# First attention: half of the second quarter's low part computed by GpSimd from a 32-bit copy, and a new order of work on four engines

**Profile.** The page is one execution under the profiler, slowest core; times in us unless marked ns, Lnnn a source line. Parts: engine busy times, 40 slices in busy tenths (PEclk is TensorE's granted clock), DMA queues, the critical chain, the costliest instruction groups (busy, mean ns, idle before and its releaser), DMA issues. The chain is left out here.

```text
span 2172.1 us, 82958 instructions
## 1 busy us (share of the span) xinstructions
PE 2031.3 (94%) x28380; PEld 1567.1 (72%) x28380; DVE 1903.7 (88%) x4323; ACT 1573.5 (72%) x3516; POOL 1571.2 (72%) x1456
## 2 busy tenths in 40 slices
PE   3899999976999999999999799999999967999999
PEld 2788888863666666666665689999999944666666
DVE  5799999987888888988988789999999968888888
ACT  3788888876555655556555578888888756888887
POOL 1577676743666666666666799999999933888887
PEclk9899999988999999999999899999999977999999
DMA  5100000002422223222220355555555520000000
GB/s 166 28 6 6 6 6 7 6 3 64 111 85 86 78 82 87 82 79 89 79 77 29 63 81 90 83 90 83 90 83 90 83 59 1 15 10 14 10 14 15
DMA packets 476443, 121.41 MB, mean 56 GB/s; under 512 B 431879, under 2 KB 446855, under 8 KB 475604
## 3 DMA queue, kind: packets, MB, share of 16 engines
q1 hardware_dynamic: 476084, 120.41, 25.1%
q10 hardware_dynamic: 288, 0.07, 0.0%
HBM read 106.51 MB, written 13.89 MB: 55 GB/s over the span
## 5 line engine op out<-in xcount | busy, mean ns | idle before, releaser
L1242 POOL TENSOR_TENSOR f_low<-f_hidden,f_high 128x512 f16<-128x512 f32 x336 | 442.2, 1321 | 217.3 <-ACT f_high L1174 215.4
L1200 DVE TENSOR_TENSOR f_hidden<-f_hidden,f_share 128x512 f32<-128x512 f32 x336 | 374.2, 1114 | 0.0
L1389 POOL TENSOR_TENSOR f_low<-f_hidden,f_high 128x512 f16<-128x512 f32 x256 | 296.4, 1159 | 74.3 <-ACT f_high L1332 74.3
L1180 ACT ACTIVATE f_act_out<-f_gate 128x512 f32<-128x512 f32 x336 | 200.3, 596 | 192.8 <-PE f_gate L1144 192.8
L1223 DVE SCALAR_TENSOR_TENSOR f_hidden<-f_up,f_act_out 128x512 f32<-128x512 f32 x336 | 229.6, 683 | 82.6 <-PE f_up L1144 50.7
L1174 ACT ACTIVATE f_high<-f_hidden 128x512 f16<-128x512 f32 x336 | 210.5, 627 | 72.8 <-DVE f_hidden L1200 71.6
L1154 PE MATMUL f_y<-w_high,f_high 128*128 128x128 f16 x1344 | 242.4, 219 | 2.2 <-POOL f_low L1242 2.2
L1790 POOL TENSOR_TENSOR a_q_head_high<-a_q_t_high,a_head_mask 128x2048 f16<-128x2048 f16 x64 | 233.0, 3640 | 14.9 <-DVE a_value L1877 7.4
L1154 PE MATMUL f_y<-w_low,f_high 128*128 128x128 f16 x1344 | 242.4, 219 | 0.0
L1154 PE MATMUL f_y<-w_high,f_low 128*128 128x128 f16 x1344 | 242.4, 219 | 0.0
L1790 POOL TENSOR_TENSOR a_q_head_low<-a_q_t_low,a_head_mask 128x2048 f16<-128x2048 f16 x64 | 233.1, 3642 | 0.0
(11 more groups left out here) (279 smaller groups left out, 8165.8 us busy)
## 6 DMA issues: line engine op xcount, KB each, us to landing
f_share<-expert_shares SPq DMA_DIRECT2D x128, 256.0 KB, 3.2
a_q_pos<-queries SPq DMA_DIRECT2D x64, 512.0 KB
f_share<-expert_shares SPq DMA_DIRECT2D x128, 128.0 KB, 3.0
relative_values<-a_rel_all SPq DMA_DIRECT2D x512, 8.0 KB
x_all<-in_x SPq DMA_DIRECT2D x4, 1024.0 KB, 8.0
f_share<-expert_shares SPq DMA_DIRECT2D x128, 32.0 KB, 1.8
queries<-a_q_parts SPq DMA_DIRECT2D x64, 64.0 KB, 3.2
a_rel<-relative_values SPq DMA_DIRECT2D x64, 64.0 KB, 2.1
```

The lines of the kernel that those rows point to most:

```text
L1180: nc.scalar.activation(act_out[m % RING][:, :], gate_ps[m % BANKS][:, :], ACT.Silu, scale=1.0 / WSCALE).then_inc(act_ready, 1)
L1200: nc.vector.tensor_tensor(hidden[r][:, :], hidden[r][:, :], share[k][:, :, :].rearrange("p t q -> p (t q)"), ALU.mult).then_inc(scaled, 1)
L1242: nc.gpsimd.tensor_tensor(low[r][:, :], hidden[r][:, :], high[r][:, :], ALU.subtract).then_inc(low_ready, 1)
L1389: nc.gpsimd.tensor_tensor(low[k][:, :], hidden[k][:, :], high[k][:, :], ALU.subtract).then_inc(low_ready, 1)
```

**Old kernel.**

- time, median of 3 runs: 2180.55 us (2179.08 to 2180.61)
- the profiled execution's own time: 2174.02 us
- its span: 2172.1 us
- PE busy in the span: 2031.3 us, 94%
- DVE busy: 1903.7 us, 88%
- ACT busy: 1573.5 us, 72%
- POOL busy: 1571.2 us, 72%

**Computes.**

```python
def _feature_map(x, fm_w, fm_b):
    z = jnp.einsum('nshd,ed->nshe', x, fm_w) + fm_b
    return jnp.concatenate([jnp.exp(z), jnp.exp(-z)], axis=-1)
v, k, q = (_feature_map(x, fm_w, fm_b) for x in (v, k, q))      # 16 heads of 8, features of 16
scores = jnp.einsum('nqhd,nkhd->nhqk', q, k) / jnp.sqrt(jnp.float32(EMBED))
attn = jax.nn.softmax(scores, axis=-1)
out = jnp.einsum('nhql,nlhd->nqhd', attn, v)
out = out.reshape(N, S, HEADS * EXP_DIM)
return out @ fc_w.T + fc_b
...
x = x + jnp.tanh(g_xattn[0]) * _L0_xattn_ref(ctx_1024, ctx_1024, _layernorm(x, axis=-1), ...)
```

**Modification.** ACT copies columns 256 to 511 (two of four heads) of the turned second quarter (u = 1) from PSUM to a new 32-bit tile `prob_1`; POOL subtracts the high part from it and writes this half of the low part. DVE's subtraction for this quarter covers only the first 256 columns. The turn of the bank waits for nothing new by name: DVE's half waits for ACT's copy, and the turn behind it waits for DVE. The mix of quarter 1 waits for POOL's half also. On all four engines the order of work in a slot is new: PE runs the mix of quarter 2 one slot later and starts the scores of quarters 0 and 1 at the end of the slot ahead, turns and mixes alternate, and POOL makes the key features of a batch in its two halves, apart, with the low part of quarter 3 a slot later. The pipeline is unrolled from slot -3 to slot B + 3 on all four.

```diff
@@ -199,7 +199,7 @@
         top = [sb(f"top{k}", [P, HQ]) for k in range(4)]
         prob = [sb(f"prob{k}", [P, HQ, KC]) for k in range(4)]
...
-        prob_3 = sb("prob_3", [KC, HQ, P])
+        prob_3, prob_1 = sb("prob_3", [KC, HQ, P]), sb("prob_1", [KC, HQ // 2, P])
         rden = [sb(f"rden{p}", [P, NH]) for p in range(2)]
...
+        prob_1_half, prob_1_low = sem("prob_1_half"), sem("prob_1_low")
         mixed_by_quarter, rden_ready, mixed_ready = sem("mixed_by_quarter"), sem("rden_ready"), sem("mixed_ready")
         mixed_turned, mixed_copied = sem("mixed_turned"), sem("mixed_copied")
         y_ready, x_biased, x_ready = sem("y_ready"), sem("x_biased"), sem("x_ready")
 
         SCALE = float(D) ** -0.5
-        LO, HI, LAST = 4, B - 4, B + 3
+        FIRST, LO, HI, LAST = -3, 4, B - 4, B + 4
         WEIGHTS = [(w_rep, io["fm_w"]), (w_sign, io["fm_sign"]), (b_rep, io["fm_b"]), (b_sign, io["row_sign"]),
                    (head_mask, io["head_mask"]), (fc_b, io["fc_b"])]
 
@@ -309,6 +310,8 @@
                             pe.wait_ge(prob_3_low, n + 1)
                         else:
                             pe.wait_ge(prob_low, 3 * n + u + 1)
+                        if u == 1:
+                            pe.wait_ge(prob_1_low, n + 1)
                         if u == 0:
                             pe.wait_ge(value_low, n + 1)
                             wait(pe, mixed_ready, n - 1)
@@ -340,23 +343,23 @@
 
                 def slot(n, p):
                     o = 1 - p
+                    prep_turn(n + 1, o)
+                    mix(n - 2, p, 2)
+                    turn(n - 1, 2)
                     mix(n - 2, p, 3)
-                    scores(n, p, 0)
-                    prep_turn(n + 1, o)
+                    prep_z(n + 1, o)
+                    turn(n - 1, 3)
+                    scores(n, p, 1)
                     fin_turn(n - 3, o)
-                    turn(n - 1, 2)
-                    turn(n - 1, 3)
-                    prep_z(n + 1, o)
-                    fin_project(n - 3, o)
-                    scores(n, p, 1)
                     mix(n - 1, o, 0)
+                    prep_value(n, p)
                     turn(n, 0)
-                    prep_value(n, p)
                     mix(n - 1, o, 1)
                     turn(n, 1)
-                    mix(n - 1, o, 2)
-
-                slots(pe, -2, LO, HI, LAST, slot)
+                    fin_project(n - 3, o)
+                    scores(n + 1, o, 0)
+
+                slots(pe, FIRST, LO, HI, LAST, slot)
 
             @block.scalar
             def _(act):
@@ -400,6 +403,14 @@
                                              trans_ps[1][0:KC, :].rearrange("k (h q) -> k h q", h=HQ),
                                              ACT.Copy).then_inc(prob_3_whole, 1)
 
+                def half_prob(n):
+                    if inside(n, 0, B):
+                        act.wait_ge(prob_ready, 4 * n + 2)
+                        wait(act, prob_1_low, n)
+                        nc.scalar.activation(prob_1[:, :, :],
+                                             trans_ps[1][0:KC, 2 * P:4 * P].rearrange("k (h q) -> k h q", h=HQ // 2),
+                                             ACT.Copy).then_inc(prob_1_half, 1)
+
                 def copy_mixed(n, p):
                     if inside(n, 0, B):
                         act.wait_ge(mixed_turned, n + 1)
@@ -415,23 +426,24 @@
 
                 def slot(n, p):
                     o = 1 - p
+                    high_value(n - 1, o)
+                    high_prob(n - 1, 0)
+                    exp(n - 1, 2)
+                    high_prob(n - 1, 1)
+                    half_prob(n - 1)
                     exp(n - 1, 3)
                     copy_xn(n + 1, o)
                     normalize(n + 3, o)
-                    copy_mixed(n - 3, o)
                     high_prob(n - 1, 2)
                     exp(n, 0)
+                    features(n + 1, o)
+                    exp(n, 1)
                     whole_prob(n - 1)
                     high_prob(n - 1, 3)
-                    features(n + 1, o)
-                    exp(n, 1)
-                    high_value(n, p)
-                    high_prob(n, 0)
-                    high_prob(n, 1)
-                    exp(n, 2)
+                    copy_mixed(n - 3, o)
 
                 act.wait_ge(weights_ready, 6)
-                slots(act, -3, LO, HI, LAST, slot)
+                slots(act, FIRST, LO, HI, LAST, slot)
 
             @block.gpsimd
             def _(pool):
@@ -446,14 +458,20 @@
                         nc.gpsimd.tensor_tensor(prob_t[3][1][:, :, :], prob_3[:, :, :], prob_t[3][0][:, :, :],
                                                 ALU.subtract).then_inc(prob_3_low, 1)
 
-                def mask_keys(n, p):
+                def low_half(n):
+                    if inside(n, 0, B):
+                        pool.wait_ge(prob_1_half, n + 1)
+                        pool.wait_ge(prob_high, 4 * n + 2)
+                        nc.gpsimd.tensor_tensor(prob_t[1][1][:, 2:4, :], prob_1[:, :, :], prob_t[1][0][:, 2:4, :],
+                                                ALU.subtract).then_inc(prob_1_low, 1)
+
+                def mask_keys(n, p, c):
                     if inside(n, 0, B):
                         pool.wait_ge(feat_ready, n + 1)
                         wait(pool, score_ready, 4 * n - 4)
-                        for c in range(2):
-                            nc.gpsimd.tensor_tensor(
-                                kfeat[p][:, c, :, :], feat[p][:, c, P:P + KC].unsqueeze(1).broadcast_to([P, HQ, KC]),
-                                own_mask[:, :].unsqueeze(2).broadcast_to([P, HQ, KC]), ALU.mult).then_inc(kfeat_ready, 1)
+                        nc.gpsimd.tensor_tensor(
+                            kfeat[p][:, c, :, :], feat[p][:, c, P:P + KC].unsqueeze(1).broadcast_to([P, HQ, KC]),
+                            own_mask[:, :].unsqueeze(2).broadcast_to([P, HQ, KC]), ALU.mult).then_inc(kfeat_ready, 1)
 
                 def high_context(n, p):
                     if inside(n, 0, B):
@@ -472,13 +490,15 @@
                                                 ALU.add).then_inc(x_biased, 1)
 
                 def slot(n, p):
-                    low_prob(n - 1)
-                    mask_keys(n + 1, 1 - p)
+                    low_half(n - 2)
+                    mask_keys(n, p, 0)
                     high_context(n + 1, 1 - p)
                     low_context(n + 1, 1 - p)
                     if not isinstance(n, int):
                         split_weights(n - LO)
-                    add_bias(n)
+                    mask_keys(n, p, 1)
+                    low_prob(n - 2)
+                    add_bias(n - 1)
 
                 def split_weights(g):
                     t32, high, low = (t[:, g, :] for t in split)
@@ -492,7 +512,7 @@
 
                 nc.gpsimd.memset(wscale[:, :], WSCALE).then_inc(weights_ready, 1)
                 pool.wait_ge(weights_ready, 6)
-                slots(pool, -1, LO, HI, LAST, slot)
+                slots(pool, FIRST, LO, HI, LAST, slot)
 
             @block.vector
             def _(dve):
@@ -526,8 +546,12 @@
                 def low_prob(n, u):
                     if inside(n, 0, B):
                         dve.wait_ge(prob_high, 4 * n + u + 1)
-                        own = [t[:, :, :].rearrange("k h q -> k (h q)") for t in prob_t[u]]
-                        nc.vector.tensor_tensor(own[1], trans_ps[u % 2][0:KC, :], own[0],
+                        W = HQ * P
+                        if u == 1:
+                            dve.wait_ge(prob_1_half, n + 1)
+                            W = HQ // 2 * P
+                        own = [t[:, :, :].rearrange("k h q -> k (h q)")[:, 0:W] for t in prob_t[u]]
+                        nc.vector.tensor_tensor(own[1], trans_ps[u % 2][0:KC, 0:W], own[0],
                                                 ALU.subtract).then_inc(prob_low, 1)
 
                 def low_value(n, p):
@@ -567,24 +591,24 @@
 
                 def slot(n, p):
                     o = 1 - p
-                    row_max(n, 0)
-                    row_max(n, 1)
-                    subtract_max(n, 0)
-                    subtract_max(n, 1)
-                    inverse_sum(n - 2, p)
+                    statistics(n - 4)
                     low_prob(n - 1, 2)
-                    divide(n - 2, p)
-                    residual(n - 3)
                     row_max(n, 2)
-                    statistics(n - 3)
                     row_max(n, 3)
                     subtract_max(n, 2)
                     subtract_max(n, 3)
                     low_value(n, p)
                     low_prob(n, 0)
+                    residual(n - 3)
                     low_prob(n, 1)
-
-                slots(dve, 0, LO, HI, LAST, slot)
+                    row_max(n + 1, 0)
+                    row_max(n + 1, 1)
+                    subtract_max(n + 1, 0)
+                    subtract_max(n + 1, 1)
```

(4 more changed lines are left out.)

**Estimate beforehand.** TensorE's own work was taken to bound the first attention. Switches of 64 x 0.05 = 3.2 us, less about 1 us in filling and draining, were written as 2180.5 + 2.5 = 2183.0 us, range 2169 to 2194.

**Outcome.** Slower: a run takes 0.96% more time than it did.

The changed kernel takes 2200.29 us (median of 4 runs, 2197.94 to 2201.86), beside 2179.82 us before: a ratio of 1.0096, 95% interval 1.0081 to 1.011. It is slower by 20 us, about 1%.

A forecast was written before the change was run, and what follows sets the result against it.

The forecast's parts named there:

- TensorE sets the period: First attention, steady part: TensorE's own work bounds a batch of about 6.4 us; eight transposes take 0.87 us without waiting.
- relief of VectorE is worth nothing: First attention: VectorE is nearly full but follows TensorE, so taking perhaps 0.27 us a batch off it gains nothing.
- one price of 0.05 us a batch net: TensorE's order: added 32-bit blocks behind 16-bit products cost 0.05 us net a batch, 64 x 0.05 = 3.2 us.
- its strongest case for slower: TensorE: both added switches cost, the real 32-bit product more than a transpose; 0.14 us a batch, 2189.5 us; slower 0.34.
- the scores cancel: TensorE: one scores block followed 16-bit products before; now the second scores block follows transposes, within the net 0.05 us.
- TensorE loses nothing to the others: Steady part: VectorE at about 5.95 us, ScalarE about 6.0 and GpSimd all stay under 6.4 us a batch.
- 1.8 us to spare: GpSimd, steady part: 1.8 us a batch free, so it stays under 6.4 us with the added subtraction.
- the rivals: Slower: both switches cost, 2189.5 us (slower 0.34). Faster: TensorE hides waits for VectorE, up to 0.27 us, 2163 (faster 0.28).
- VectorE's half: Half of one 0.676 us subtraction leaves VectorE: at most 0.34 us a batch, perhaps 0.27 by its fixed part.
- ScalarE's copy: ScalarE gets a 77x256 copy, some 0.3 us a batch, and comes to about 6.0 us.
- The filling and draining: Slots at the pipeline's start and end: a lighter VectorE shortens TensorE's waits there, about 1 us less in all.
- 3.2 less 1: Whole time: 3.2 us for 64 batches at 0.05, less about 1 us in filling and draining; written as 2.5 us.

**Why the prediction was wrong.**

**The outcome.** The kernel became 20 us slower, and the main cause is the new order of work, not the transfer of half a subtraction to GpSimd. With the transfer alone, under the old orders, the ratio was 1.0002 (0.9991 to 1.0013); with the new orders alone, without the transfer, it was 1.0116 (1.0097 to 1.0135), about the changed kernel's 1.0096. A batch takes 6.773 us instead of 6.417. The 0.356 us have two parts: 0.16 us of waiting of TensorE for GpSimd, once a batch, and 0.20 us more of TensorE's own time for the same matmuls in another sequence. The prediction had nothing for the first part and 0.05 us for the second.

**Right: TensorE sets the period, and relief of VectorE is worth nothing.** The prediction took this from eight transposes that follow one another at 0.109 us with no wait, and from VectorE waiting for scores. The run with the transfer alone showed it: VectorE went from 97.09 to 93.94 us busy in 100, and the period stayed at 6.417 us. The Trainium skill, Perfetto Trace Analysis, section Identifying the Most-Contended Engine, says that matmul busy time is no good measure of how near TensorE is to its roofline. The trace agrees: TensorE shows 100 us busy in 100 in the kernel before and in the changed one, whose batches take 5.5% longer for the same matmuls. It was the starts of the blocks that told.

**Half right: the order costs TensorE time, but the price was put at a quarter.** The prediction charged one price of 0.05 us a batch net for the additional changes from 16-bit to 32-bit work, and 0.14 us in its strongest case for slower. Measured, without the wait, it is 0.195 us, in two terms.

The first is 32-bit work behind 16-bit products, and it is worth 0.12 us net. The feature product behind a mix costs 0.777 instead of 0.696 us, one of the turns that stood together 0.478 instead of 0.437, and the turn of the values 0.259 instead of 0.218; against that the turn of the first quarter no longer follows a mix and costs 0.437 instead of 0.478. This term was tested by itself: in the kernel before, moving one mix, in two halves, between 32-bit blocks raised the period from 6.417 to 6.547 us, where the prices gave 6.55, and the time by 0.21% (0.11 to 0.31%). Here the step that failed is the price: two changes were added, as the prediction counted, but it charged one of them, at the rate of a transpose, and left both, at 0.14 us, to its strongest case for slower.

The second term wasn't in the prediction, and it is no change of width: 32-bit blocks beside the scores. The turn of the mixed rows costs 0.274 us behind the scores and 0.218 behind another turn (0.056), and a block of scores costs 0.093 us behind a turn and 0.070 behind a mix (0.02), so the prediction was nearly right that the scores cancel. With GpSimd's call earlier, this turn put back behind another turn and the mix ahead of the feature product taken away, the period was 6.479 us in one batch and 6.595 in the next, instead of 6.612 with GpSimd's call alone. The shorter batches show the 0.13 us that the two prices make; in the longer ones TensorE seems to wait. That kernel's ratio was 1.0037 (1.0026 to 1.0049).

**Wrong: that TensorE loses nothing to the others.** The prediction added up each engine's work for a batch, found GpSimd with 1.8 us to spare, and concluded that all stay off the path. The sum was right (76 us busy in 100) and the conclusion wrong. This is the other step that failed, a wait of 0.16 us put at nothing, because it didn't look at where in GpSimd's sequence the work stands. The new order puts the low part of the last quarter behind the second half of the key features and the split of the weights, 4.65 us behind the arrival of the features; TensorE's mix needs this low part, and TensorE runs the next batch's feature product right behind that mix. So the ring from the features over GpSimd, the mix, the feature product and ScalarE back to the features has 6.78 us with no slack in it. With that one call moved ahead on GpSimd, and nothing else, the period fell to 6.612 us and the ratio to 1.0057 (1.004 to 1.0074). An idle share of 24% on an engine says nothing of a ring that passes through it: GpSimd waited 1.1 us a batch for the features and was late by 0.15 us for the mix.

**Wrong: the range.** It reached to 2194 us, since its upper end was made of switches alone. The wait for GpSimd, 8.5 us by the two ratios, was not among the rivals at all. TensorE's own blocks at 0.195 us (12 us in 62 batches) and the wait at 0.16 (10 us) together give the 22 us by which the stage ends later in the trace.

**The smaller terms.** VectorE's half was put at 0.27 us less and was 0.255; ScalarE's copy at 0.3 us and took 0.375 by itself, at no cost to the period. The filling and draining were to be 1 us shorter; in the trace the 22.2 us by which the stage ends later are those of the steady part, so nothing of that was seen, and no run shows the term. The sum itself, 3.2 less 1, gives 2.2 us, where the prediction wrote 2.5.

**What stays open.** Whether the new orders of VectorE and ScalarE are good for anything under a better order of TensorE. With TensorE's blocks grouped nearly as before and GpSimd's call moved, the wait-free prices of the blocks sum to 6.415 us, but 0.17 us of new waits, of which the trace names those for VectorE, made it 6.589 us, and the ratio 1.004 (1.0024 to 1.0056). Open too is why a transpose costs more behind the scores. No kernel here was faster than before.

**What to carry to other kernels.**

In a pipeline with a fixed order on every engine, first write down for the slowest engine what each block costs behind each kind of neighbour, by the starts in the timeline, and price a new order as the sum over its neighbourhoods; the shares of busy time can't show it. Then follow each value that comes back to the same engine around the ring of its producers: the longest ring sets the period, whatever share of time its engines are idle, and work on a less busy engine that nobody waits for (here the split of the weights) belongs behind the work that somebody waits for. Moving work off an engine that is 97% busy gives nothing if it is not the one that the others follow.

**What the runs showed of the hardware.**

- A 32-bit block costs TensorE more behind 16-bit products than behind 32-bit transposes: four transposes 0.478 us instead of 0.437, the feature product (four instructions of 128x205) 0.777 instead of 0.696. The whole difference lies between the first and the second instruction of the block, which start 150 ns apart instead of 109, and 257 instead of 176. There the second weight load starts 42 and 84 ns behind the first instruction, and within 3 ns of it where nothing is lost.
- The width isn't all: a first transpose takes 165 ns behind the scores (32-bit, 64x308) and 109 behind another transpose, and a block of scores starts 0.093 us later behind four transposes than another block does.
- A likely reason for the first of these is that a weight load can't hide behind so short a product: the loads of 32-bit weights show 146 to 191 ns, while the 77x17 products follow one another at about 25 ns. That is inferred from the durations and wasn't tested by itself, and it says nothing of the price behind the long scores. The Trainium skill, TensorE: Matmul & The Clock Gate, section Architectural detail: the array is 16× 32×32, not 1× 128×128, says that TensorE's queue can pull weight loads ahead of matmuls in flight, which fits with loads that hide behind long matmuls; no run here shows the queue itself.
- A wait of TensorE of 0.15 us didn't show as idle matmul time, since the modelled end of the matmul before covered it (busy 100.00 of 100 us); it showed in the rows of the weight loads, as 9.6 us in 44 waits, and in the starts. The Trainium skill, Perfetto Trace Analysis, section Tensor Engine Instruction (MATMUL, LD_WEIGHTS), says that the end time of its instructions is estimated and not observed, and the trace agrees by this number.
